# A third PSUM bank for the first layer's units, GpSimd's norm and sums between the groups, and the attention's end in the next group's first slots

### What is the reference?

```python
def xattn(queries, keys, values):                # queries = layernorm(x), keys = values = ctx
    ...
    corr = irfft(rfft(qT) * conj(rfft(kT)))      # one per head channel, over 128 lags
    weights, delay = top_k(corr, 9)
    agg = sum(softmax(weights)[i] * roll(vT, delay[i]) for i in range(9))
    return agg @ Wo + bo

def fff(x, node_w, node_b, w1, b1, w2, b2):      # 16 leaves, 64 units each
    ...                                          # four decisions by node_w, node_b give the leaf
    hidden = relu(x @ w1[l] + b1[l]) * one_hot(leaf)[l]
    return sum over l of hidden[l] @ w2[l] + one_hot(leaf) @ b2

x = x + xattn(layernorm(x), ctx, ctx)
y = layernorm(x)
q, k, v = fff(y, q trees), fff(y, k trees), fff(y, v trees)
x = x + softmax(q @ k.T / sqrt(128)) @ v
```

### What does the change do?

The first layer's units go into three PSUM banks in turn, and wait for the gate of three steps before instead of two. The shared banks `turn` become three: spectra of x, scores, probabilities and the attention share one, the lag weights, the aggregate, the output projection and the routing another, and the weights' spectrum, the projection of groups 2 and 3 and the turned x2 the third; the first context spectrum and the first projection use the new bank. The same renaming is made where ScalarE and VectorE read them (not all shown). GpSimd's norm of x for group 3 and its sums of x and the output bias for groups 2 and 3 leave the middle of the first group: they come after the first group's cast of the leaves (norm, bias of group 2) and after the second group's (bias of group 3). For all groups but the last, the turning of the probabilities goes to the end of the group, in the place of the attention's product, which goes to step 1 of the next group; VectorE's last sums of the attention go to steps 2 and 3, and its sum of the lag weights from step 2 to step 0. ScalarE takes x2 and the lag weights before the trees' outputs where both are in one step.

```diff
@@ -41,14 +41,15 @@
 
 FIRST = dict(ninth=0, ninth_off=1, weigh=2, lag_sum=3, turn=3, wspec=5, prod2=(6, 7), agg=9, scale=10, outproj=11,
              residual=12, mean1=13, rstd1=14, norm1=15, xturn=16, split=17, route=17, decide=18, path=19, select=20,
-             x=7, q=9, prod=(10, 11), corr=13, top=16, less8=17, scores=20, smax=21, pturn=23,
+             x=7, q=9, prod=(10, 11), corr=13, top=16, less8=17, scores=20, smax=21,
              ninth2=19, ninth2_off=22, weigh2=23)
-LATER = dict(lag_sum=2, turn=1, wspec=3, prod2=(4, 5), agg=7, scale=8, outproj=9,
+LATER = dict(lag_sum=0, turn=1, wspec=3, prod2=(4, 5), agg=7, scale=8, outproj=9,
              residual=10, mean1=11, rstd1=12, norm1=13, xturn=14, split=15, route=16, decide=17, path=18, select=19,
-             x=5, q=7, prod=(8, 9), corr=11, top=14, less8=15, scores=18, smax=20, pturn=23,
+             x=5, q=7, prod=(8, 9), corr=11, top=14, less8=15, scores=18, smax=20,
              ninth2=18, ninth2_off=21, weigh2=22)
 AHEAD = 4
 BUFFERS = 6
+HID_BANKS = 3
 
 F32 = mybir.dt.float32
 F32R = mybir.dt.float32r
@@ -237,9 +238,9 @@
         s_sum = sb("s_sum", [P, G])
         s_rsum = sb("s_rsum", [P, G])
 
-        hid_ps = [bank("hid_ps0"), bank("hid_ps1")]
+        hid_ps = [bank(f"hid_ps{i}") for i in range(HID_BANKS)]
         mlp_ps = [bank("mlp_ps0"), bank("mlp_ps1")]
-        turn = [bank(f"turn_ps{i}") for i in range(4)]
+        turn = [bank(f"turn_ps{i}") for i in range(3)]
 
         def by_seq(psum):
             return psum[:, :].rearrange("p (b n) -> p b n", b=G)
@@ -302,10 +303,10 @@
             return x_all[:, group]
 
         def q_bank(i):
-            return (turn[0], turn[2], turn[3], turn[3])[i]
+            return (hid_ps[2], turn[1], turn[2], turn[2])[i]
 
         def corr_bank(i):
-            return turn[3] if i == 1 else turn[2]
+            return turn[2] if i == 1 else turn[1]
 
         @block.sync
         def _(sp):
@@ -460,17 +461,16 @@
             norm_x(2)
             for g in range(GROUPS):
                 for s in range(STEPS):
-                    if g == 0:
-                        if s == PAIRS + 1:
-                            add_output_bias(2)
-                        if s == 2 * PAIRS:
-                            norm_x(3)
-                        if s == 2 * PAIRS + 3:
-                            add_output_bias(3)
                     if MASKED[g, s] is not None:
                         subtract_high(g, s)
-                    if g + 1 < GROUPS and s == STEPS - 1:
-                        take_leaves(g + 1)
+                if g + 1 < GROUPS:
+                    take_leaves(g + 1)
+
+                if g == 0:
+                    norm_x(3)
+                    add_output_bias(2)
+                if g == 1:
+                    add_output_bias(3)
 
         @block.tensor
         def _(pe):
...
@@ -601,17 +601,18 @@
                     pe.wait_ge(w1_split, tree + 1)
                 n = STEPS * g + s
                 masked = MASKED[g, s] is not None
-                if n > 1:
-                    ordinal = MASKED[divmod(n - 2, STEPS)]
+                before = n - HID_BANKS
+                if before >= 0:
+                    ordinal = MASKED[divmod(before, STEPS)]
                     if ordinal is None:
-                        pe.wait_ge(masked_lo_done, plain_steps(*divmod(n - 2, STEPS)))
+                        pe.wait_ge(masked_lo_done, plain_steps(*divmod(before, STEPS)))
                     else:
                         pe.wait_ge(gated_done, ordinal)
-                else:
+                elif n < 2:
 
                     pe.wait_ge(ctx_spec_done, 3 + n)
                 x_hi, x_lo = x2_hi[g % 2][:], x2_lo[g % 2][:]
-                dst = hid_ps[s % 2][:]
+                dst = hid_ps[s % HID_BANKS][:]
                 nc.tensor.matmul(dst, w1_hi[:, tree, units], x_hi, start=True, stop=False)
                 nc.tensor.matmul(dst, w1_hi[:, tree, units], x_lo, start=False, stop=False)
                 last = nc.tensor.matmul(dst, w1_lo[:, tree, units], x_hi, start=False, stop=masked)
@@ -633,6 +634,9 @@
                     pe.wait_ge(sel_w_done, TREES + 1)
                     if tree == 2:
                         pe.wait_ge(mlp_done, TREES * g + 1)
+                    if g > 0 and tree == 0:
+
+                        pe.wait_ge(v_turned, g)
                     if g == 0 and tree < 2:
 
                         pe.wait_ge(k_done, GROUPS)
...
@@ -715,12 +719,14 @@
                             follow_paths(j)
                     if i is not None:
                         if s == at["x"]:
-                            x_spectra(i, turn[2])
+                            x_spectra(i, turn[1])
                         if s == at["q"]:
                             project_x(i, q_bank(i))
                         if s == at["corr"]:
                             correlate(i)
-                    if s == at["pturn"]:
+                    if g > 0 and s == 1:
+                        attend(g - 1)
+                    if g + 1 == GROUPS and s == STEPS - 1:
                         turn_probs(g)
                     leaf_outputs(g, s)
                     if s == at["scores"]:
@@ -731,7 +737,7 @@
                     hidden_units(j, AHEAD - 2)
                     turn_v(g)
                     hidden_units(j, AHEAD - 1)
-                    attend(g)
+                    turn_probs(g)
                 else:
                     turn_last_v(0)
                     turn_last_v(1)
@@ -739,10 +745,10 @@
                     attend_last(1)
 
             idle_products(11, mlp_ps[1])
-            ctx_spectra(0, turn[0])
-            project_k(0, turn[3])
-            project_v(0, turn[1])
-            x_spectra(0, turn[2])
+            ctx_spectra(0, hid_ps[2])
+            project_k(0, turn[2])
+            project_v(0, turn[0])
+            x_spectra(0, turn[1])
             project_x(0, q_bank(0))
             ctx_spectra(1, hid_ps[0])
             correlate(0)
...
@@ -862,23 +868,23 @@
                         relu_hi(g, s + AHEAD)
                     if j is not None and s in (STEPS - AHEAD, STEPS - AHEAD + 1):
                         relu_hi(j, s + AHEAD - STEPS)
-                    if s == PAIRS:
-                        take_output(g, 0)
-                    if s == 2 * PAIRS:
-                        take_output(g, 1)
                     if j is not None:
                         if s == at["turn"]:
                             take_lag_weights(j)
                         if s == at["xturn"]:
                             take_x2(j)
+                    if s == PAIRS:
+                        take_output(g, 0)
+                    if s == 2 * PAIRS:
+                        take_output(g, 1)
                     if i is not None:
                         if s == at["x"]:
-                            take_x_spectra(i, turn[2])
+                            take_x_spectra(i, turn[1])
                         if s == at["less8"] + 1:
                             lag_exps(i)
                     if s == at["smax"] + 1:
                         softmax_exps(g)
-                    if s == at["pturn"]:
+                    if g + 1 == GROUPS and s == STEPS - 1:
                         take_probs(g)
                     if s + AHEAD < STEPS:
                         relu_full(g, s + AHEAD)
@@ -887,6 +893,7 @@
                     relu_hi(j, AHEAD - 2)
                     take_turned_v(g)
                     relu_hi(j, AHEAD - 1)
+                    take_probs(g)
                 else:
                     act.wait_ge(v_half_turned_ps[0], 1)
                     copy(v_sb[:, 0:2], by_seq(hid_ps[0])[:, 0:2]).then_inc(v_half_turned[0], 1)
...
@@ -1162,7 +1169,9 @@
                             dropped = drop_ninth(found)
                         if s == at["weigh"]:
                             lag_weights(1, dropped)
-                    elif s == 0:
+                    elif s == 2:
+                        attention_out(g - 1, (0, 1))
+                    elif s == 3:
                         attention_out(g - 1, (2, 3))
                     if j is not None:
                         if s == at["lag_sum"]:
@@ -1215,7 +1224,6 @@
                 if j is not None:
                     split_masked(j, AHEAD - 2)
                     split_masked(j, AHEAD - 1)
-                    attention_out(g, (0, 1))
                 else:
                     last_attention_out()
 
```

More of the change, by code:

```diff
@@ L552, in turn_lag_weights @@
                 for b in range(G):
-                    last = nc.tensor.transpose(by_seq(turn[1])[:, b], lag_w[:, b], ident)
+                    last = nc.tensor.transpose(by_seq(turn[0])[:, b], lag_w[:, b], ident)
                 last.then_inc(lag_wT_ps, 1)
@@ L561, in lag_spectra @@
                     pe.wait_ge(lag_exp_done, 2 * G)
-                nc.tensor.matmul(turn[3][:], dft, flat(lag_wT), start=True, stop=True).then_inc(w_spec_ps, 1)
```

(49 more changed lines are left out.)

6 lines of the change are left out of this document (3 added, 3 removed).

### Where does the old version spend its time?

The page is one execution under the profiler, slowest core; times in us unless marked ns, Lnnn a source line. Parts: engine busy times, 40 slices in busy tenths (PEclk is TensorE's granted clock), DMA queues, the critical chain, the costliest instruction groups (busy, mean ns, idle before and its releaser), DMA issues.

```text
span 241.5 us, 3560 instructions
## 1 busy us (share of the span) xinstructions
PE 218.7 (91%) x1113; PEld 175.8 (73%) x1113; DVE 156.6 (65%) x406; ACT 143.0 (59%) x284; POOL 137.4 (57%) x131
## 2 busy tenths in 40 slices
PE   7779887999999769799999997999979979999983
PEld 6677775787888457587888675878857858888862
DVE  3639777796679554677589878467697626455522
ACT  3326653655825356656644596487447764888861
POOL 4390707587757975017735656066646830989860
PEclk9999999999999959999999999999999999999999
DMA  6998000038300000493110000853300019340001
GB/s 210 312 302 274 0 0 3 16 91 171 87 6 0 0 0 3 104 216 88 52 38 0 0 0 20 182 124 86 90 0 0 0 58 222 106 112 2 3 0 43
DMA packets 19171, 18.24 MB, mean 76 GB/s; under 512 B 1360, under 2 KB 18032, under 8 KB 19152
## 3 DMA queue, kind: packets, MB, share of 16 engines
q1 hardware_dynamic: 18960, 17.83, 29.3%
q10 hardware_dynamic: 192, 0.18, 0.3%
HBM read 16.56 MB, written 1.44 MB: 75 GB/s over the span
## 4 chain that ended last, share of the span: by engine, by line
PE 67%; DVE 15%; ACT 8%; issue 5%; POOL 3%; DVEq 0%; POOLq 0%
PE hid_ps L615 7%; PE hid_ps L616 7%; PE hid_ps L617 7%; PE mlp_ps L642 7%; PE mlp_ps L648 7%; PE mlp_ps L643 6%; DVE gated L1110 3%; ACT masked_hi L825 3%; PE turn_ps L536 2%; ACT w_raw L847 2%; PE turn_ps L537 2%; PE mlp_ps L481 2%; PE turn_ps L508 2%; PE hid_ps L624 2%; PE turn_ps L678 2%
## 5 line engine op out<-in xcount | busy, mean ns | idle before, releaser
L457 POOL TENSOR_TENSOR masked_lo<-gated,masked_hi 128x512 fp32r<-128x512 f32 x76 | 97.0, 1290 | 70.4 <-ACT gated L831 69.4
L825 ACT ACTIVATE masked_hi<-gated 128x512 fp32r<-128x512 f32 x76 | 47.9, 630 | 56.1 <-DVE gated L1110 55.9
L1110 DVE SCALAR_TENSOR_TENSOR gated<-hid_ps,b_col,w_raw 128x512 f32<-128x512 f32 x76 | 56.5, 748 | 33.5 <-PE hid_ps L617 30.0
L831 ACT ACTIVATE gated<-gated 128x512 f32<-128x512 f32 x76 | 47.0, 618 | 0.0
L615 PE MATMUL hid_ps<-x_hi,w_hi 128*128 128x512 f32 x96 | 39.6, 413 | 2.7 <-DVE gated L1110 2.2
L642 PE MATMUL mlp_ps<-masked_hi,w_hi 128*128 128x512 f32 x96 | 41.7, 434 | 0.0
L648 PE MATMUL mlp_ps<-masked_lo,w_hi 128*128 128x512 f32 x96 | 38.6, 402 | 0.8 <-POOL masked_lo L457 0.8
L643 PE MATMUL mlp_ps<-masked_hi,w_lo 128*128 128x512 f32 x96 | 38.3, 399 | 0.0
L616 PE MATMUL hid_ps<-x_lo,w_hi 128*128 128x512 f32 x96 | 38.2, 398 | 0.0
L617 PE MATMUL hid_ps<-x_hi,w_lo 128*128 128x512 f32 x96 | 38.1, 396 | 0.0
L1121 DVE SCALAR_TENSOR_TENSOR masked_lo<-hid_ps,masked_hi 128x512 fp32r<-128x512 f32 x20 | 13.8, 689 | 17.6 <-ACT masked_hi L825 17.3
(11 more groups left out here) (140 smaller groups left out, 323.7 us busy)
## 6 DMA issues: line engine op xcount, KB each, us to landing
w_raw<-leaf_rows_dram SPq DMA_DIRECT2D x38, 256.0 KB, 4.6
w_raw<-w_dram SPq DMA_DIRECT2D x6, 512.0 KB, 7.0
ctx_sb<-ctx_dram SPq DMA_DIRECT2D x4, 256.0 KB, 5.2
out_dram<-x_all SPq DMA_DIRECT2D x3, 256.0 KB, 4.3
x_all<-x_dram SPq DMA_DIRECT2D x2, 256.0 KB, 4.2
x_all<-x_dram SPq DMA_DIRECT2D x1, 512.0 KB, 8.8
sel_raw<-sel_rows_dram SPq DMA_DIRECT2D x1, 432.0 KB, 9.5
leaf_rows_dram<-sel_raw SPq DMA_DIRECT2D x4, 96.0 KB, 1.7
```

What stands on the lines that cost most here:

```text
L457: nc.gpsimd.tensor_tensor(masked_lo[:, s % BUFFERS], gated[n % GATED_BUFFERS][:], masked_hi[:, s % BUFFERS].bitcast(F32), ALU.subtract).th ...
L825: nc.scalar.activation(masked_hi[:, s % BUFFERS], source, ACT.Relu).then_inc(masked_hi_done, 1)
L831: nc.scalar.activation(buf, buf, ACT.Relu).then_inc(gated_relu_done, 1)
L1110: nc.vector.scalar_tensor_tensor(gated[n % GATED_BUFFERS][:], hid_ps[s % 2][:], b1_col[:, s:s + 1], masks[load % MASK_BUFFERS][:, (n - 1) ...
```

### How fast was the old version?

| | |
|---|---|
| median of 3 runs | 243.66 us (242.01 to 243.98) |
| the profiled execution | 243.31 us, span 241.5 us, mean granted clock 0.986 |
| PE (TensorE matmul) busy | 218.7 us, 91% |
| PEld (weight load) busy | 175.8 us, 73% |
| DVE (VectorE) busy | 156.6 us, 65% |
| ACT (ScalarE) busy | 143.0 us, 59% |
| POOL (GpSimd) busy | 137.4 us, 57% |
| chain that ended last | PE 67%, DVE 15%, ACT 8%, issue 5%, POOL 3% |

### Faster or slower?

New time over old: 0.9653, so faster.

| | before | changed |
|---|---|---|
| median | 243.64 us (242.01 to 243.98, 4 runs) | 234.4 us (234.06 to 234.74, 4 runs) |
| ratio | 1 | 0.9653, 95% interval 0.9622 to 0.9683 |
| span of the profiled execution | 241.5 us | 232.5 us |
| mean granted clock | 0.986 | 1.0 |
| PE busy | 218.7 us, 91% | 215.7 us, 93% |

What follows compares the result with a forecast made beforehand. TensorE was taken to set the pace from 48 us on. Gains of 3.5 + 2.3 + 3.6 + 1.7 = 11.1 us would give 232.6 us; with 1.6 us given back, 234.2 us was predicted, range 230.5 to 239.0.

Steps and rivals of the forecast that it cites:

- TensorE sets the pace, and its arithmetic stays: From 48 us on TensorE is mostly 9 tenths busy or more; only its idle and half-clock time can be won.
- GpSimd's norm held up TensorE by 3.5 us: First group, 78 to 90 us: moving norm_x(3) and a bias sum into GpSimd's later idle gap removes 3.5 us of idle.
- The clock comes back, 2.3 us: First group, after that idle time: some 12 matmuls at half clock, 0.43 us apart instead of 0.23, return to full clock.
- Three waits for the exponentials go, 3.6 us: Three of turn_probs' four waits, 4.8 us in all, move behind the next group's first units and go; the last stays.
- Attend: The attention's product moves along with turn_probs and should meet no new wait; no size given.
- The third bank removes 1.7 us of gate waits in the later groups: Later groups: a third bank lets TensorE run one step further ahead of a late gate, taking 1.7 us of waits.
- 1.6 us given back for waits that only move: Added back for three shared banks instead of four, attention's end among masked steps, and gated buffers as the next limit.
- The strongest way to the other side: Group boundaries: fuller first slots delay gates and banks, TensorE idles, clock falls two or three times; near 246 us; slower 0.02.

### Why was the prediction right, and which of its steps were off?

The kernel became 9.2 us faster (243.64 to 234.4 us, ratio 0.9653, 0.9622 to 0.9683), and 234.2 us was forecast. The total was right; of its terms the exponentials' was right, those of GpSimd's norm, the clock and the bank were too large, and one part of the change had no price.

The main cause is that TensorE, which sets the pace, lost idle time and half-clock time in two places: 4.0 us in the third tree of the first group, where GpSimd's norm had held up the engines, and 3.8 us at the ends of the groups, where it had waited for exponentials. The traces of before and after, cut at the matmul that opens each tree (a group is three trees), give the sizes:

| part | forecast us | measured us | shown by |
|---|---|---|---|
| GpSimd's norm out of the first group, with ScalarE's order | 5.8 (order not priced) | 4.46 - 0.50 = 4.0 | the two alone: third tree of group 0 and boundary 24.43 to 19.97 us |
| turn_probs away from the exponentials | 3.6 | 3.8 | three boundaries 2.15, 2.15, 2.17 us shorter, three next trees 0.90, 0.90, 0.89 us longer |
| third bank | 1.7 | 0.75 | first projection to first tree 40.81 to 40.85 us in five kernels with two banks, 40.08 to 40.10 us in three with three |
| start of the run | 0 | 0.58 | first projection at 8.00 and 7.42 us |
| waits that only move | -1.6 | in the rows above | |

- **TensorE sets the pace, and its arithmetic stays.** Right. Its idle time and its clock account for the whole difference; the shares of the other engines hardly moved.
- **GpSimd's norm held up TensorE by 3.5 us.** The cause was read rightly, the size of what its removal gives was not. Before, VectorE waits 2.92 us for GpSimd's masked_lo ahead of the gate at 82.40 us, and the copy of x_hi that the routing waits for comes behind it. The forecast took the whole idle time from 78 to 90 us for this one cause, and did not ask what would be late next. With GpSimd's norm moved and nothing else, the way from the tree's opening to the routing fell from 5.85 to 3.71 us; undoing the same move in the changed kernel lengthens it from 3.25 to 5.37 us. That is 2.1 us, and the second tree became 0.5 us longer, for a reason that was not foreseen (it is told with the hardware below). The wait for x_hi itself only went from 2.21 to 1.83 us. TensorE gets there sooner, and another chain now ends in the same place: VectorE is late with its Newton steps and the norm of x1, so its gate is late, ScalarE's relu waits for that gate, and ScalarE's two copies come behind the relu. In the changed kernel the wait is still 1.4 us. ScalarE's order, with x_hi copied ahead of the tree's output, gives another 0.48 us each time (3.71 to 3.23 us, 3.74 to 3.25 us).
- **The clock comes back, 2.3 us.** Right in its outcome, near in its size, wrong in its cause. The matmuls come 0.43 us apart at 1.2 GHz and 0.23 us at 2.4 GHz in the trace. The Trainium skill's page "TensorE: Matmul & The Clock Gate" ("Wait — 56ns, not 53.3ns?") gives 426.7 and 215.7 ns for 512 columns; this trace agrees on the first and shows 0.233 us for the second. The twelve matmuls from the routing on take 5.26 us before and 3.07 us in the changed kernel, 2.2 us less. Over the whole way from the routing to the next tree, GpSimd's part and ScalarE's order alone shorten it from 18.58 to 16.74 us, by 1.84 us. The forecast was that moving GpSimd's norm would bring this. Moved alone, the clock still fell in two runs of four (mean clock 0.992, 241.4 us and more, against 239.5 us and less). It took the ScalarE order too. With both parts the mean clock is 0.997 or more in all twelve runs of three kernels (the changed one, the same with two banks, and the one before with only these two parts); with GpSimd's part and without the order it fell in five of eight runs, and without GpSimd's part in all eight runs of two kernels (the attention's end moved alone, and the changed kernel with GpSimd's part put back). The order had been passed over as a side matter. With it undone alone, the run whose clock stays up takes 0.4 us more than the changed kernel and the others 1.4 to 2.4 us.
- **Three waits for the exponentials go, 3.6 us.** Right. The forecast took three quarters of 4.8 us. The four waits were three of 1.4 us and one of 0.6 us, and 4.2 us went; 0.8 us of new waits for the copy ahead of the turned v came. The net of the three boundaries is 3.8 us. Attend (L695) met no wait in its new place. With this part alone in the kernel before, runs of like clock were 3.9 us shorter.
- **The third bank removes 1.7 us of gate waits in the later groups.** The step failed, though the waits did vanish. Where TensorE had waited 1.44 us for a gate, with two banks in the kernel before and in the changed one alike, it now runs one step further and waits 1.02 us for the norm of x1 in the same queue of VectorE, and 0.6 us more for the lag exponentials elsewhere. From the first tree's start on, the changed kernel with two banks takes the same time to 0.1 us. The 0.75 us that the bank does bring are in the first group's preparation, where the fifth step's units no longer wait for the third step's bank to be read (0.48 us of idle time, and the issue around it). That was not in the sum.
- **1.6 us given back for waits that only move.** Right in kind: the new norm wait, exponential wait and copy wait are 1.0, 0.6 and 0.8 us. The 0.50 us of the second tree of the first group come on top.
- **The strongest way to the other side**, a falling clock at fuller group boundaries, did not happen: the mean clock is 0.997 to 1.0.

So the forecast of 9.5 us came out at 9.0 us between the profiled executions partly by luck, because its misses cancel: too much for the norm's idle time, the clock and the bank, nothing for ScalarE's order and a start that happened to be 0.58 us earlier. What decides the clock in a single run stays open. In the profiled runs the wait for x_hi is 2.2 to 2.5 us in the three kernels that keep GpSimd's norm in place, whose clock fell in every run that shows it, 1.8 to 1.9 us in the two kernels whose clock fell in five runs of eight, and 1.3 to 1.4 us in the three whose clock fell in none of twelve; it was read in one run of each kernel only, and no kernel lies between.

### What carries over to other kernels?

Idle time of the pacing engine belongs to the last wait in each gap, one by one. Taking away what a gap waits for gives only the way to the next chain that ends in the same place, so look for that chain before pricing the gap: here 2.1 us of 3.5 us. A deeper buffer did nothing where the same late engine also had the next instruction that was needed: ask what TensorE will wait for one step later. An order of two copies on an engine that is half idle can decide over the clock of the engine that sets the pace, so price each reordering that the diff holds.

### What did the runs show of the hardware?

Small VectorE instructions with two inputs in SBUF wait for the end of GpSimd's subtraction of 128x512 elements when it runs at the same time. VectorE's timeline of the changed kernel, in the Newton steps of x1:

```profile
76.42 0.16 DVE L975 SCALAR_TENSOR_TENSOR newton<-newton,var_eps 128x4 f32<-128x4 f32 x1
76.62 1.25 DVE L978 SCALAR_TENSOR_TENSOR rstd<-newton,rstd 128x4 f32<-128x4 f32 x1
77.78 0.74 DVE L1117 SCALAR_TENSOR_TENSOR gated<-hid_ps,b_col,w_raw 128x512 f32<-128x512 f32 x1
```

and GpSimd's at that time:

```profile
76.55 1.29 POOL L458 TENSOR_TENSOR masked_lo<-gated,masked_hi 128x512 fp32r<-128x512 f32 x1 [0.78 <-ACT gated L837]
```

The same instruction in the kernel before, when GpSimd was in the small instructions of its norm:

```profile
77.44 0.16 DVE L971 SCALAR_TENSOR_TENSOR rstd<-newton,rstd 128x4 f32<-128x4 f32 x1
```

An instruction of 0.16 us takes 1.25 us and ends at 77.87 us, as GpSimd's subtraction does at 77.84 us. All 42 Newton instructions (128x4) that start within such a subtraction in the eight profiled runs end 0.01 to 0.03 us after it. Not every GpSimd instruction does this: before, two of them, at 75.42 and 75.61 us, took 0.17 and 0.16 us beside GpSimd's power of 128x4 elements, from 75.37 to 76.41 us. The Trainium skill's page "GPSIMD Engine Reference" ("1. Specifications") says that GpSimd shares its SBUF interfaces with VectorE, and names VectorE's instructions with two SBUF inputs among those that collide. With the subtractions the trace agrees. The gate has one of its two large operands in PSUM: at 74.47 us in the changed kernel it takes 0.75 us beside a whole subtraction from 74.48 us on.

With GpSimd's part of the change alone the instruction is again 1.24 us long, beside a subtraction that ends with it. The gate and the norm of x1 behind it come later, and TensorE's turning of that norm (L577) and the wait around it take 0.86 us up to the tree's opening, where before they take 0.36 us. So the second tree of the first group takes 17.88 to 17.91 us in the kernels with GpSimd's norm moved and 17.38 us in those without.

The delay reaches further. From 76.62 us on VectorE is busy without a gap up to this gate, ScalarE's relu waits for it, and then comes the copy that ends TensorE's wait of 1.38 us at 82.95 us:

```profile
80.93 0.73 DVE L1117 SCALAR_TENSOR_TENSOR gated<-hid_ps,b_col,w_raw 128x512 f32<-128x512 f32 x1
81.69 0.63 ACT L831 ACTIVATE masked_hi<-gated 128x512 fp32r<-128x512 f32 x1 [0.30 <-DVE gated L1117]
82.23 0.58 ACT L784 ACTIVATE x_hi<-turn_ps 128x512 fp32r<-128x512 f32 x1
```

The gate wait of 1.44 us in group 2, which the third bank only moved, has the same instruction ahead of it. With two banks, VectorE ahead of the matmul at 174.06 us:

```profile
172.13 1.21 DVE L978 SCALAR_TENSOR_TENSOR rstd<-newton,rstd 128x4 f32<-128x4 f32 x1
173.27 0.74 DVE L1117 SCALAR_TENSOR_TENSOR gated<-hid_ps,b_col,w_raw 128x512 f32<-128x512 f32 x1
```

No run here keeps the Newton steps and the subtraction apart in the changed kernel, so what these two waits would be without the collision is not shown.

The granted clock differs between runs of one kernel: with GpSimd's part alone the runs without the half-clock stretch take 239.1 to 239.5 us and those with it 241.4 to 241.6 us. By the traces one stretch of 3.4 us at half clock (0.72 in its window of 6 us) costs 1.0 to 1.2 us from the routing to the next tree (17.92 against 16.74 us, 15.72 and 15.55 against 14.57 us, with and without it), so it is about half of the 2 us between such runs; where the rest arises is open, and the opening products alone differ by up to 0.9 us between profiled runs. The change took most of this spread away: 242.01 to 243.98 us before, 234.06 to 234.74 us after.
